# Two layers of a graph network: every destination looked up by matmul, one-hot rows kept in DRAM, and shorter turns between the stages

### What is the reference?

```python
h = maximum(layernorm(x), 0)
# layer 0: 4 heads, softmax over the edges of a receiver, twice (radial, tangential)
delta = proj[sender] - proj[receiver]
alpha = e / segment_sum(e, receiver)[receiver]
out = segment_sum(alpha[:, :, None] * delta, receiver)      # both kinds added, mean of heads
x = x + h + nan_to_num(out) @ w_out
h = maximum(layernorm(x), 0)
# layer 1: three rounds over the same edges, row = src, col = dst, x starts as h
for l in range(3):
    f1 = relu(x[row] @ nb_W[l] + nb_b[l]); f2 = relu(x[col] @ self_W[l] + self_b[l])
    a = relu(concat([f1, f2]) @ att1_W[l] + att1_b[l]) @ att2_W[l] + att2_b[l]
    mask = clip(sigmoid(a) * 1.5 - 0.45, 0, 1)
    d = clip((segment_sum(mask, row) + 1e-6) ** -0.5, 0, 10)
    x = segment_sum((mask * d[row] * d[col])[:, None] * x[col], row)
    out = out + x
```

### What was edited?

The 64 fetches of destinations are gone, with their table in DRAM; the scatter stage looks up all 49 chunks. The weights of tiles 128 to 195 are no longer spread at the start of that stage and kept aside, but are spread at chunk 32, when the bank is free. In layer 1, the one-hot rows of 18 lookups are made in chunks 41 to 46 of the first gather stage, those of the 15 others in aggregation 0, all are stored in DRAM, and aggregations 0 and 1 load them four deep; aggregation 2 makes its own as before. 33 chunks are looked up and 16 fetched (every third from chunk 1) in place of 30 and 19. The gathered tiles are zeroed by DMA from a tile of zeros in place of 49 GpSimd memsets. The last chunk of each gather stage is worked on after all others have been finished, the sigmoid's table is called for ahead of it, and the second pair of row sum scans is replaced by a product with run flags that are made once.

```diff
-FETCHED = 16
-BROUGHT = [c for c in range(1, T1 // C) if c % 5 in (0, 3)]
+BROUGHT = [c for c in range(1, T1 // C - 2) if c % 3 == 1]
...
+        def last_alone(n, stages, order):
+            for i in range(n - 1):
+                for lag, fn in order:
+                    if i >= lag:
+                        fn(i - lag)
+            done = {fn: n - 1 - lag for lag, fn in stages}
+            for i in range(n - 1, n + max(lag for lag, _ in stages)):
+                for lag, fn in stages:
+                    if lag and done[fn] <= i - lag < n - 1:
+                        fn(i - lag)
+            for lag, fn in sorted(stages, key=lambda stage: stage[0]):
+                fn(n - 1)
...
-        LOOKED = range(FETCHED, NC1)
+        LOOKED = range(NC1)
...
             def weigh(c, b, j):
-                if c == 0:
-                    v.wait_ge(signal("sm_back"), 1)
-                if c == HELD // C:
-                    v.tensor_copy(bank[2][:, 0:(T - HELD) * HEADS], LATER)
-                    v.drain()
+                if c % (HELD // C) == 0:
+                    v.wait_ge(signal("sm_back"), c // (HELD // C) + 1)
...
             def later_weights(c):
-                for k in ([*range(7)], [*range(7, KC)])[c] if c < 2 else ():
-                    ins = halves_added(pe, 1, k)
-                    if k == KC - 1:
-                        ins.then_inc(signal("sm_back"), 1)
+                if c == HELD // C:
+                    pe.wait_ge(signal("m_z"), c)
+                    for k in range(KC):
+                        ins = halves_added(pe, 1, k)
+                    ins.then_inc(signal("sm_back"), 1)
...
+        EARLY, BATCH = 18, 3
+        def made(c):
+            first = BATCH * (c - FOUND - 4)
+            return range(first, first + BATCH) if 0 <= first < EARLY else ()
+        def hot_store_sp(sp, j):
+            sp.wait_ge(signal("o_hot"), j + 1)
+            sp.dma_start(hot_d[j], HOH[j % BATCH] if j < EARLY else HOTS[j % 4]).then_inc(signal(f"hot_out{j % 2}"), 16)
+        def hot_make_act(s_, j):
...
+            s_.activation(HSQ[j % 2], HID[j % BATCH], ACT.Square, bias=row_of[:, 0:1])
+            s_.drain()
+            s_.activation(HOH[j % BATCH], HSQ[j % 2], ACT.Relu, bias=one_c[:, 0:1], scale=-1.0).then_inc(signal("o_hot"), 1)
...
-                for c in range(cleared, upto):
-                    g.wait_ge(signal("z_done"), c + 1)
-                    g.memset(far[:, C * c:C * c + C, :], 0.0)
+            g.wait_ge(signal("far_clear"), 16 * NC1)
...
+                def hot_load(j, l=l):
+                    if j >= 4:
+                        sp.wait_ge(signal("o_mm"), LOOKUPS_BEFORE[l] + j - 3)
+                    sp.dma_start(HOTS[j % 4], hot_d[j]).then_inc(signal(f"mask_or_hot{j % 4}"), 16)
...
-            both(ccol[0:RB1, 0:1], ccol[0:RB1, 1:2])
-            v.tensor_tensor(PF, PF, PB_, ALU.add)
-            v.drain()
-            v.tensor_tensor(PF, PF, MT, ALU.subtract).then_inc(signal("r_total"), 1)
+            v.scalar_tensor_tensor(MR, RUNF, ccol[0:RB1, 0:1], MR, ALU.mult, ALU.add)
+            v.drain()
+            v.scalar_tensor_tensor(PF, RUNB, ccol[0:RB1, 1:2], MR, ALU.mult, ALU.add).then_inc(signal("r_total"), 1)
...
+        def sigmoid_ready(s_):
+            s_.activation(ccol[:, 7:8], one_c[:, :], ACT.Sigmoid)
...
-            def fetch_dst(c):
...
-                for u in range(C * c, C * c + C):
-                    g.indirect_dma_start(farf[:, u:u + 1], None, dstf_d, bass.IndirectOffsetOnAxis(ap=perm1[:, u:u + 1], axis=0),
-                                         bounds_check=top, oob_is_err=False).then_inc(landed, 16)
```

More of the change, by code:

```diff
@@ L120, in build @@
         degree_d = dram("degree_factors", (SL1, 1))
+        hot_d = dram("one_hot_rows", (NC1 - len(BROUGHT), P, C * P), BF16)
         big = sb("big", [P, T, ROWF])
@@ L247, in build @@
         OFF = [SQ[:, b, 2:4].rearrange("p c d f -> p (c d f)").bitcast(BF16) for b in range(2)]
+        HOTS = [*OH, *OFF]
+        HID = [regs[:, 6400 + k * 256:6656 + k * 256].bitcast(BF16) for k in range(4)]
+        HSQ = [regs[:, 7424 + k * 256:7680 + k * 256].bitcast(BF16) for k in range(2)]
+        HOH = [regs[:, 7936 + k * 256:8192 + k * 256].bitcast(BF16) for k in range(4)]
         PICK = [den[:, 1024 + k * 256:1280 + k * 256] for k in range(C)]
@@ L269, in build @@
         SWAP = sb("SWAP", [P, P])
+        runs = sb("runs", [RB1, 512])
+        RUNF, RUNB = runs[:, 0:256], runs[:, 256:512]
         tiny_c = sb("tiny_c", [P, 1])
@@ L1045, in rows_in @@
         def rows_in(k):
-            return pairs_in(k) + 16 * C * len(range(k, FETCHED, RING))
+            return pairs_in(k)
         def ring_need(use, i):
@@ L1075, in looked_at, with ids_need, hot_in_need @@
             return lambda i: [j for j, step in enumerate(at_) if step == i]
-        def ids_need(l, j):
-            b = j % 2
-            return 16 * (sum(len(range(b, len(LOOKUPS[k]), 2)) for k in range(l)) + j // 2 + 1)
+        def ids_need(j):
+            return 16 * (len(range(EARLY + j % 2, len(LOOKUPS[0]), 2)) + j // 2 + 1)
+        def hot_in_need(l, j):
+            return 16 * (len(range(j % 4, NCH, 4)) + l * len(range(j % 4, EARLY, 4)) + j // 4 + 1)
+        def made(c):
+            first = BATCH * (c - FOUND - 4)
+            return range(first, first + BATCH) if 0 <= first < EARLY else ()
@@ new lines, in hot_out_need, with hot_id_sp @@
+        def hot_out_need(k, j):
+            return 16 * len(range(k, j, 2))
+        def hot_id_sp(sp, j):
+            c = LOOKUPS[0][j]
+            if j >= BATCH:
+                sp.wait_ge(signal("o_hot"), j - BATCH + 1)
+            sp.dma_start(HID[j % BATCH], row_d[:, C * P * c:C * P * (c + 1)].broadcast_to([P, C * P])).then_inc(signal("hot_ids"), 16)
+        def hot_store_sp(sp, j):
+            sp.wait_ge(signal("o_hot"), j + 1)
+            sp.dma_start(hot_d[j], HOH[j % BATCH] if j < EARLY else HOTS[j % 4]).then_inc(signal(f"hot_out{j % 2}"), 16)
@@ new lines, in hot_make_act @@
+        def hot_make_act(s_, j):
+            if j % BATCH == 0:
+                s_.wait_ge(signal("hot_ids"), 16 * (j + BATCH))
+                for k in range(2):
+                    if hot_out_need(k, j):
+                        s_.wait_ge(signal(f"hot_out{k}"), hot_out_need(k, j))
+            s_.activation(HSQ[j % 2], HID[j % BATCH], ACT.Square, bias=row_of[:, 0:1])
+            s_.drain()
+            s_.activation(HOH[j % BATCH], HSQ[j % 2], ACT.Relu, bias=one_c[:, 0:1], scale=-1.0).then_inc(signal("o_hot"), 1)
@@ new lines, in late_id_sp, with late_hot_act @@
+        def late_id_sp(sp, j):
+            c = LOOKUPS[0][j]
+            if j >= EARLY + 2:
+                sp.wait_ge(signal("o_hot"), j - 1)
+            sp.dma_start(RB[j % 2], row_d[:, C * P * c:C * P * (c + 1)].broadcast_to([P, C * P])).then_inc(signal(f"o_ids{j % 2}"), 16)
+        def late_hot_act(s_, j):
+            s_.wait_ge(signal(f"o_ids{j % 2}"), 16 * ((j - EARLY) // 2 + 1))
+            s_.activation(HSQ[j % 2], RB[j % 2], ACT.Square, bias=row_of[:, 0:1])
+            s_.drain()
+            s_.wait_ge(signal("o_mm"), j - 3)
+            if j >= EARLY + 4:
+                s_.wait_ge(signal(f"hot_out{j % 2}"), hot_out_need(j % 2, j - 3))
+            s_.activation(HOTS[j % 4], HSQ[j % 2], ACT.Relu, bias=one_c[:, 0:1], scale=-1.0).then_inc(signal("o_hot"), 1)
@@ L1105, in L1_pool @@
             g.wait_ge(signal("degrees_out"), 32)
[L1106 to L1110, removed]
-                for c in range(cleared, upto):
-                    g.wait_ge(signal("z_done"), c + 1)
-                    g.memset(far[:, C * c:C * c + C, :], 0.0)
-                cleared = upto
-            g.drain()
+            for i in range(len(BROUGHT)):
+                bring_degrees(g, 0, i, top)
+            g.wait_ge(signal("far_clear"), 16 * NC1)
             for l in range(1, LAYERS):
@@ L1168, in L1_sp @@
                     sp.dma_start(base_d[e], VS[:, b].rearrange("p k f -> p (k f)")).then_inc(signal(f"h_stored{b}"), 16)
-            sp.wait_ge(signal("row_out"), 48)
+                if c == FOUND + 4:
+                    sp.wait_ge(signal("row_out"), 48)
+                for j in made(c - 1):
+                    hot_store_sp(sp, j)
+                for j in made(c) if c < NC1 else ():
+                    hot_id_sp(sp, j)
+            for k in range(2):
+                sp.wait_ge(signal(f"hot_out{k}"), hot_out_need(k, EARLY))
             sp.wait_ge(signal("h_t"), NC1)
@@ L1190, in L1_sp @@
                 if l < 2:
-                    for j in range(2):
-                        spread(j)
+                    if l:
+                        sp.wait_ge(signal("o_mm"), LOOKUPS_BEFORE[l])
+                        for k in range(2):
+                            sp.wait_ge(signal(f"hot_out{k}"), hot_out_need(k, len(LOOKUPS[0])))
+                    for j in range(4):
+                        hot_load(j)
+                    if l == 0:
```

(63 more changed lines are left out.)

48 lines of the change are left out of this document (16 added, 32 removed).

### Where does the old version spend its time?

How to read it: one execution, slowest core, us unless ns; L and a number is a source line. 1 busy time by engine, 2 the same in 40 slices (tenths; PEclk the granted TensorE clock), 3 DMA queues, 4 the chain that set the end, 5 groups by cost and what they waited for, 6 DMA issues and landing times.

```text
span 2716.0 us, 33414 instructions
## 1 busy us (share of the span) xinstructions
PE 1566.2 (58%) x8927; PEld 1234.9 (45%) x8927; DVE 1963.1 (72%) x5428; ACT 1219.6 (45%) x2824; POOL 1858.5 (68%) x1851
## 2 busy tenths in 40 slices
PE   1136766766529991465665446556656465666663
PEld 0125656665426660354554335344445344444442
DVE  6769988999879991455556437688668798667664
ACT  0016666666306660233333338644448644444442
POOL 0037777777786777777777747777757577747776
PEclk9998788888659995678778678888889788876555
DMA  0014444444202222322222113433323433324442
GB/s 8 0 58 130 130 133 135 136 131 140 75 12 63 73 71 50 87 67 60 66 60 56 38 30 80 93 101 105 107 74 88 101 99 107 106 77 119 121 123 77
DMA packets 279713, 230.00 MB, mean 85 GB/s; under 512 B 157728, under 2 KB 209728, under 8 KB 279399
## 3 DMA queue, kind: packets, MB, share of 16 engines
q1 hardware_dynamic: 222439, 188.06, 24.3%
q0 software_dynamic: 57088, 39.80, 7.0%
HBM read 155.18 MB, written 84.31 MB: 88 GB/s over the span
## 4 chain that ended last, share of the span: by engine, by line
POOL 59%; issue 20%; DVE 8%; PE 5%; DMA 3%; DVEq 3%; ACT 2%; SPq 1%; ACTq 0%; POOLq 0%
POOL big L1122 15%; POOL G L1102 14%; POOL regs L2021 7%; POOL out L1129 7%; POOL regs L2012 7%; POOL x_after_layer L696 6%; POOL late L1090 3%; DVE big L1734 2%; DVEq L1733 1%; PE bank L1590 1%; ACT den L1493 1%; DMA x_after_layer<-big,scat_i 1%; DMA XC<-row_of_far_degree 1%; DMA G<-x_after_layer,far_i 1%; POOL big L1113 0%
## 5 line engine op out<-in xcount | busy, mean ns | idle before, releaser
L1122 POOL DMA_INDIRECT big<-layer_rows,late x392 | 400.9, 1023 | 141.6 <-issue 118.8
L2012 POOL DMA_INDIRECT regs<-in_x,G x196 | 198.4, 1012 | 229.7 <-DVEq L1864 170.3
L1590 PE MATMUL bank<-regs,SQ 99*128 99x256 bf16 x1308 | 220.6, 337 | 82.7 <-ACT SQ L1485 78.6
L1129 POOL DMA_INDIRECT out<-G,scat_i x196 | 195.6, 998 | 100.0 <-issue 61.9
L2021 POOL DMA_INDIRECT regs<-in_x,G x196 | 217.0, 1107 | 60.0 <-issue 58.8
L1102 POOL DMA_INDIRECT G<-x_after_layer,own_i x196 | 200.3, 1022 | 64.7 <-issue 58.8
L1102 POOL DMA_INDIRECT G<-x_after_layer,far_i x196 | 196.9, 1005 | 65.5 <-issue 65.5
L696 POOL DMA_INDIRECT x_after_layer<-big,scat_i x196 | 192.6, 983 | 67.5 <-issue 57.3
L1090 POOL DMA_INDIRECT late<-degree_factors,late x152 | 151.5, 997 | 98.1 <-DMA degree_factors<-den 54.8
L1590 PEld LDWEIGHTS bank<-regs,SQ 99*128 99x128 bf16 x1308 | 150.6, 119 | 139.0 <-ACT SQ L1485 94.8
L440 PE MATMUL bank<-regs 128*128 128x128 f32 x784 | 127.2, 313 | 113.5 <-DVE den L398 113.3
(11 more groups left out here) (423 smaller groups left out, 5388.2 us busy)
## 6 DMA issues: line engine op xcount, KB each, us to landing
den<-in_x SPq DMA_DIRECT2D x96, 256.0 KB
x_after_layer<-den SPq DMA_DIRECT2D x96, 256.0 KB, 2.0
regs<-x_after_layer SPq DMA_DIRECT2D x96, 256.0 KB
out<-regs SPq DMA_DIRECT2D x96, 256.0 KB, 2.0
XC<-row_of_far_degree SPq DMA_DIRECT2D x109, 128.0 KB, 3.4
layer_rows<-TS SPq DMA_DIRECT2D x98, 128.0 KB
regs<-row_of_edge SPq DMA_DIRECT2D x82, 128.0 KB
regs<-sought SPq DMA_DIRECT2D x49, 196.0 KB
```

Of the source, the lines that this page charges most:

```text
L1122: ahead(g, l, REVERSED, lambda u, l=l: g.indirect_dma_start(far[:, tile_of(u // C, u % C), :], None, xt_d[l - 1], bass.IndirectOffsetOnAxi ...
L1129: g.indirect_dma_start(out, bass.IndirectOffsetOnAxis(ap=scat_i[1][:, u:u + 1], axis=0), SUM[b][:, k, :], None, bounds_check=top, oob_is_e ...
L1590: ins = pe.matmul(bank[2 + 2 * b + k // 2][:, (k % 2) * 256:(k % 2) * 256 + 256], OH[b][0:RB1 + 1, k * P:(k + 1) * P], TAB[0:RB1 + 1, part ...
L2012: g.indirect_dma_start(GR[:, c % DEEP, k, 0, :], None, a["x"], bass.IndirectOffsetOnAxis(ap=own0[:, c * C + k:c * C + k + 1], axis=0), bou ...
```

### What were the times without the change?

| | |
|---|---|
| median of 3 runs | 2726.5 us (2719.11 to 2726.62) |
| the profiled execution: time, span | 2717.77 us, 2716.0 us |
| busy: PE, DVE, ACT, POOL | 1566.2, 1963.1, 1219.6, 1858.5 us |
| chain that ended last, by engine | POOL 59%, issue 20%, DVE 8%, PE 5%, DMA 3%, DVEq 3%, ACT 2% |
| mean TensorE clock granted | 0.79 |

### What was expected?

POOL was taken to bound the scatter and gather stages, ScalarE the aggregations, with VectorE next in aggregation 1. Minus 3, 10, 5 and 12 us sum to minus 30, giving 2697 us, 8 times in 10 between 2672 and 2719.

### Did it help?

Change in run time: +0.74%.

The changed kernel takes 2742.8 us (median of 4 runs, 2742.3 to 2745.6), against 2723.5 us for the kernel before: a ratio of 1.0074, 95% interval 1.0058 to 1.0091. It is slower by about 20 us, where 2697 us had been forecast.

The account below looks back on a forecast made before the run.

Parts of the forecast that it names:

- The scatter stage stays neutral, minus 3 us for the late weights: Layer 0 scatters, paced by POOL: 16 added lookups fit beside it, neutral; spreading late weights at chunk 32 gives minus 3 us.
- Aggregation 1: minus 10 us, since ScalarE is relieved: Layer 1: loaded one-hot rows cut ScalarE to about 60 us, VectorE sets the pace, about 102 us with waits, minus 10.
- Aggregation 0: minus 5 us: Layer 1: still makes 15 one-hot rows, and needs its first fetched chunk at chunk 1 in place of 3; minus 5 us.
- The three ends of gather stages and the row sum: minus 12 us: Sigmoid table load off the chain, shorter last-chunk wait: about minus 3 us each; shorter row sum minus 4; minus 12 in all.
- The gather stages stay with GpSimd: Gather stages: POOL (GpSimd) keeps setting their pace; no gain or loss was put on this.
- The rival that was named: Scatter stage: VectorE at 6 us per chunk over POOL's 5.3, 35 us more, gains halved, about 2746 us; any slowdown given 0.04.

### Why was the prediction wrong?

The kernel before took 2723.5 us and the changed one 2742.8 us, ratio 1.0074. The prediction said 2697 us.

Two aggregations of layer 1 are spoken of below, of rounds 0 and 1, by the time from their first fetch of a degree factor to the first gather behind them. In each, 49 chunks are weighed; a chunk's degree factors are looked up by a one-hot row or fetched by GpSimd, 4 fetches a chunk.

The main cause of the measured outcome is the keeping of one-hot rows in DRAM. Two runs that differ in this and in the zeroing of the gathered tiles alone show it: with rows made in place (and 19 fetched chunks) the kernel took 0.9984 of the time of the kernel before, with rows stored and loaded 1.0045, 2726.5 against 2742.9 us. With the zeroing left on DMA and the rows made in place, the changed kernel already fell from 1.0074 to 1.0031. The zeroing put back on GpSimd alone gave 1.0064 (1.0046 to 1.0083), not told apart from 1.0074. The cost appears in two places. Making 18 rows in the last chunks of the first gather stage of layer 1 puts 4.2 us of ScalarE into each chunk's turn there, which then takes 11.7 us against the 10.8 us in which GpSimd brings a chunk; the way from the last gather to the first degree fetch took 35.0 us with it and 29.7 us without. And in aggregation 0 the stores and loads of one-hot rows stand in one program order with the stores of the new rows, for which ScalarE then waited 18.0 us; the aggregation took 133.3 us with them and 122.4 without, and the wait fell to 4.2 us. That the order of this queue is the means is read from the waits; the runs show the stored rows as the cause, and rule out the amount of DMA traffic (139 GB/s in both) and the time for starting DMAs (60.4 us in the 122.4 us, 38.4 us in the 129.1 us that the stage took with stored rows and the zeroing on GpSimd). The second cause is the pattern of 33 lookups and 16 fetched chunks: put back to 30 and 19 in a kernel with rows made in place, it moved the ratio from 1.0020 to 0.9984, each against the kernel before on its own chip. Whether it is the number of lookups or their places, no run parts.

Point by point:

- **"The scatter stage stays neutral, minus 3 us for the late weights": right.** GpSimd's 196 scatters took 252.0 us in both kernels, and 252.1 in the kernel before with nothing changed but the 16 added lookups (ratio 1.0008, 0.9999 to 1.0018). From the last edge gather to the first scatter, the time fell from 115.9 to 111.7 us, a little more than the 3 forecast; it did not with the lookups alone (116.0), and the weights are the only other edit in that stretch. The fetches beside the softmax were off the path, as said.
- **"Aggregation 1: minus 10 us, since ScalarE is relieved": the step that failed first.** ScalarE was read as the limit because it was busy for 99.2 of 112 us. The chain of the kernel before says otherwise: in a stretch of 15 us from the middle of the stage it is on TensorE for 61% and on ScalarE for 26%. With ScalarE at 64.5 us the stage took 115.5 us (113.7 before by the same marks), and ScalarE waited 43.9 us for VectorE's values in place of 1.7. The stage is a ring: VectorE picks and multiplies, ScalarE weighs, TensorE turns, VectorE scans, ScalarE empties the bank, TensorE turns the next and does the next lookup. What the relief is worth depends on the lookups. With 30 the stage took 114.5 us with rows in place and 111.5 with loaded rows, 3 us less and no more than single traces scatter by: GpSimd's 76 fetches alone take 97.8 of the 111.5 us. With 33 it took 124.1 in place and 115.5 loaded, 9 us less. But the 3 added lookups had cost 10 us in place, 114.5 to 124.1, and the prediction priced them at 6 us of VectorE (measured: 96.4 us busy for 91.3) and at nothing for the rest of the ring.
- **"Aggregation 0: minus 5 us": wrong in sign.** It counted ScalarE's passes and how early the first fetched chunk is needed, and not what the one DMA queue had to issue, nor in what order. Nor did it see that GpSimd paced this stage in the kernel before, with 107.1 us from its first fetch to its last; the changed kernel took that load off (82.0 us), and the time came back behind it. It took 133.3 us where 114 were expected: 10.9 us of the 19 vanish with rows made in place, and 3.0 us with the old pattern on top (122.4 to 119.4); the rest is the gain of 5 us that never was. With the old pattern and rows in place GpSimd is back at 107.1 us. Zeroing cost 4 us in one trace beside the stored rows (133.3 against 129.1), and nothing without them (122.4 both ways).
- **"The three ends of gather stages and the row sum: minus 12 us": in part right, in part sized too large, and the first end of the wrong sign.** (The terms given for it, three times 3 and 4, make 13.) The shorter row sum came as forecast: from the sigmoid to the first degree fetch, in the third round to the first output row, are 14.7, 14.1 and 27.5 us before and 13.6, 13.1 and 26.2 in the changed kernel, some 3.4 us in all. The rest did not. Where no one-hot rows are made, the way from the last gather to the first degree fetch fell from 31.3 to 29.6 us, 1.0 of it by the row sum; in the changed kernel it rose to 35.0. In the second stage the sigmoid's table load left its place in front of the sigmoid and stood on the chain all the same, ahead of the last chunk's first bank; from the start of the last gather to the sigmoid are 10.2 us against 10.4. Working on the last chunk alone also leaves TensorE with gaps: in the 8 us up to the sigmoid its granted clock was 0.78, a mean between its two levels, after waits of 1.1 and 0.9 us between products, against 0.94 before, and two products of the same shape took 0.99 us on the chain against 0.43. The second and third ends moved by -1.2 and +2.2 us, and over all kernels with the new order by -3 to +2.5: not resolved by single traces.
- **"The gather stages stay with GpSimd": right for the fetches, but it hid the loss.** The making of 18 one-hot rows was moved into a stage that was written off as GpSimd's, with ScalarE busy for a third of it. No term of the sum asked where that work went.
- **The rival that was named** (lookups in every step of the scatter stage slow VectorE to 6 us a chunk) is refuted by the scatters' unchanged 252.0 us. The kernel did end where that rival put it, for other reasons.

What is left when the three costly parts are taken out is 0.9984 (0.9970 to 0.9998), some 4 us. That agrees in size with the 4 us of the late weights, but which part brings them was not run by itself. Nor was tried whether the one-hot rows would pay if their DMAs went out from another engine's queue. The Trainium skill (DMA: Bandwidth & Descriptors, "Issuing engines are not separate DMA queues") says that DMAs share the same 16 engines whoever starts them, and that a second starting engine saves only the time of starting them. In aggregation 0 of the changed kernel starting added up to 71.4 us of 133.3, of which 27.0 went to the zeroing, and the queue's waits at loads for other engines' results to 24.7 and 12.8 us beside it; what a second engine would give by taking over either, no run here shows.

### What carries over to other kernels?

An engine that is busy for 90% of a stage need not be its limit, least of all where the stage is a ring of several engines. The chain of work in the trace of the kernel before tells: in the middle of one aggregation it was with TensorE for 61% and with ScalarE for 26%, in the middle of the other with GpSimd alone, and with 30 lookups 35 us taken off ScalarE gave 3 us. Work moved out of a stage must be priced where it lands; the last few chunks of a gather stage have no slack behind them, even where the stage's average has plenty. And a DMA queue is a program: each load or store put into it with a wait of its own can hold back the store that another engine is waiting for, so count the waits ahead of the one DMA on the path, not only its bytes.

### What did the runs show of the hardware?

The table load took 1.28 us wherever it stood:

```profile
2038.78 1.28 ACT L1521
```

The Trainium skill (ScalarE: Activation LUTs, "What ACT_TABLE_LOAD costs") states about 1283 ns for the load and a drain beside it. The trace agrees on the load and shows no such drain around this one: the activation ahead of it ended at 2038.76 us, and the one behind it began at 2040.07. Called for early, the load at 2038.78 us is still on the chain that ended last. In the third round it was not: there it had ended by 2440.96 us, while the last fetch landed at 2444.15.

One indirect fetch, the last of round 2 in the changed kernel, took 7.22 us to land, where the last one of round 2 before took 2.32:

```profile
2436.93 7.22 DMA big<-layer_rows,late
```

It stood on the chain and is 5 us of the 28 us by which the two traces differ; the timed runs differ by 20. Such a landing of 7.2 us for this fetch stands in four of the six traces with the last chunk alone, and in neither of the two without; whether the new order brings it on is open. GpSimd's own part scatters too: it was busy for 400 to 408 us with the 392 fetches of new rows in the eight traces.
